# Cross attention's inputs fetched during the recurrence, and the second cross attention's unread products left out

## The diff under test

The context, the mask and the six small tensors of the first cross attention get a home (`EarlyWeights`) that exists before the recurrence: the upper columns of the buffer `dots`, which the recurrence uses for inner products and whose lower 4,096 columns later hold `wo`. The mask and the context are loaded once the last far inner products have been copied out of `dots`, the six tensors once the last far products have read theirs. The first cross attention issues none of these loads, and its `k_spread` and `probsT` lie in the lower columns. SyncE goes there straight to the loads of the scales. In the second cross attention the unread products are gone.

```diff
+EARLY_ROOM = 2 * (T - 32) * B * 16
+class EarlyWeights:
+    NAMES = ("c0_mask_col", "head_rows8", "c0_bias_qk", "c0_w_qk", "c0_wv", "c0_bias_v")
+    def __init__(self, nc, stack, g):
+        s = Section(nc, stack, "early")
+        self.dram = g.dram
+        self.room = s.sb("room", [P, EARLY_ROOM])
+        self.loaded = s.sem("loaded")
+        self.all = 16 * (len(self.NAMES) + 2)
+        end = EARLY_ROOM
+        self.mask, self.ctx = (self.room[:, end - i * B * D:end - (i - 1) * B * D].rearrange("p (b d) -> p b d", b=B) for i in (1, 2))
+        end -= 2 * B * D
...
+        self.lowest = end
+    def load_context(self, sp):
+        sp.dma_start(self.mask, self.dram["c0_mask"].partition_broadcast(P)).then_inc(self.loaded, 16)
+        sp.dma_start(self.ctx, self.dram["ctx_2048"].rearrange("b t d -> t b d")).then_inc(self.loaded, 16)
+    def load_tensors(self, sp):
+        for name, tensor in self.tensors.items():
+            sp.dma_start(tensor, self.dram[name]).then_inc(self.loaded, 16)
...
-        dots = s.sb("dots", [P, LANES, 2, FAR])
+        dots = early.room[:, :].rearrange("p (l c j) -> p l c j", l=LANES, c=2)
...
+                wait_far_laid(sp)
+                early.load_context(sp)
                 far_psum.wait(sp, BLOCKS - 1)
                 far_out.wait(sp, 2 * (BLOCKS - 1))
                 reduced.wait(sp, reduced_before(PER_BLOCK * (BLOCKS - 1) + 6))
                 wo_loaded.rise(sp.dma_start(wo, g.dram["a0_wo"]))
+                far_added.wait(sp, PER_BLOCK * (BLOCKS - 1))
+                early.load_tensors(sp)
...
-        k_spread = s.sb("k_spread", [P, B, PER_BLOCK, S])
+        k_spread = w.room[:, 0:B * PER_BLOCK * S].rearrange("p (n k s) -> p n k s", n=B, k=PER_BLOCK)
...
-        probsT = s.sb("probsT", [P, 2, UNIT_HEADS, 2, T])
+        probsT = w.room[:, B * PER_BLOCK * S:][:, 0:4 * UNIT_HEADS * T].rearrange("p (u h c t) -> p u h c t", u=2, h=UNIT_HEADS, c=2)
...
                 sp.sem_clear(retired)
-                w.load_cross0(sp)
                 sp.wait_ge(w.cross0_loaded, w.cross0_all)
...
-                def unread(bank):
-                    pe.matmul(bank[:, 2 * T:4 * T], g.ident[:, :], bcast(g.ones[:, :], 1, 2), start=True, stop=True)
...
                     if u >= 2:
                         pe.wait_ge(negated, u - 1)
-                    if kv_from_ctx:
-                        unread(p_scores[u % 2][0])
```

More of the change, by code:

```diff
@@ L133, in bcast, with __init__ @@
     return ap.unsqueeze(axis).broadcast_to(shape[:axis] + [count] + shape[axis:])
+class EarlyWeights:
[9 more added lines that the diff above has]
+        end -= 2 * B * D
+        self.tensors = {}
+        for name in self.NAMES:
+            shape = list(g.dram[name].shape)
+            size = int(np.prod(shape[1:]))
+            view = self.room[0:shape[0], end - size:end]
+            self.tensors[name] = view if len(shape) == 2 else view.rearrange("p (a b) -> p a b", a=shape[1])
+            end -= size
+        self.lowest = end
[5 more added lines that the diff above has]
+            sp.dma_start(tensor, self.dram[name]).then_inc(self.loaded, 16)
 class Weights:
-    def __init__(self, nc, stack, g):
+    def __init__(self, nc, stack, g, early):
         s = self.section = Section(nc, stack, "w")
@@ L149, in tensors @@
             return {name: s.sb(name, list(d[name].shape)) for name in names}
-        self.cross0 = tensors(("c0_mask_col", "head_rows8", "c0_bias_qk", "c0_w_qk", "c0_wv", "c0_bias_v"))
-        self.cross0_mask = s.sb("c0_mask", [P, B, D])
-        self.ctx = s.sb("ctx", [P, B, D])
+        self.cross0, self.cross0_mask, self.ctx = early.tensors, early.mask, early.ctx
+        self.cross0_loaded, self.cross0_all, self.room = early.loaded, early.all, early.room[:, 0:early.lowest]
         self.attn1 = tensors(("a1_wq", "a1_wk", "a1_wv", "a1_wo", "a1_bias_qk", "a1_bias_vo", "cos_sin", "head_rows16"))
@@ L156, in __init__ @@
         self.pad_int = s.sb("pad_int", [P, B, T], I32)
-        self.cross0_loaded, self.scales_loaded = s.sem("cross0_loaded"), s.sem("scales_loaded")
+        self.scales_loaded = s.sem("scales_loaded")
         self.attn1_loaded, self.cross1_loaded, self.moe_loaded = (s.sem(f"{k}_loaded") for k in ("attn1", "cross1", "moe"))
@@ L164, in load @@
             sp.dma_start(tensor[:], self.dram[name]).then_inc(loaded, 16)
[L166 to L170, removed]
     def load_layer1(self, sp):
@@ L183, in load_moe, with layer0_attention @@
         self.moe_all = 16 * 4
-def layer0_attention(nc, g):
+def layer0_attention(nc, g, early):
     H, HD = 16, P
@@ L2284, in _ @@
                 dve.wait_ge(constants_set, 3)
-        retired = layer0_attention(nc, g)
+        early = EarlyWeights(nc, st, g)
+        retired = layer0_attention(nc, g, early)
         with ExitStack() as late:
-            w = Weights(nc, late, g)
+            w = Weights(nc, late, g, early)
             with ExitStack() as mid:
```

## What the kernel has to compute

```python
x = x + _L0_attn_ref(_layernorm(x, axis=-1), L0_attn_Wq, ...)      # gated delta recurrence over 128 steps, 16 heads
x = x + _L0_xattn_ref(_layernorm(x, axis=-1), ctx_2048, mask, mask, L0_xattn_Wq, ...)
x = x + _L0_ffn_ref(_layernorm(x, axis=-1), ...)                   # 4-bit weights with scales
x = x + _L1_attn_ref(_layernorm(x, axis=-1), L1_attn_Wqkv, ...)    # causal, 16 heads
x = x + _L1_xattn_ref(_layernorm(x, axis=-1), ctx_2048, ctx_2048, mask_BxS2_if1, L1_xattn_w_q, ...)   # 32 heads
x = x + _L1_ffn_ref(_layernorm(x, axis=-1), ...)                   # 16 experts, top 4, and a shared one

def _L0_xattn_ref(target, source, target_mask, source_mask, Wq, bq, Wk, bk, Wv, bv):   # 16 heads of 8 over 128 channels
    q = jnp.einsum('oc,bct->bot', Wq, target) + bq[None, :, None]
    k = jnp.einsum('oc,bcs->bos', Wk, source) + bk[None, :, None]
    v = jnp.einsum('oc,bcs->bos', Wv, source) + bv[None, :, None]
    dot = jnp.einsum('bhdt,bhds->bhts', q, k) / math.sqrt(HEAD_DIM)
    dot = mask * dot - (1.0 - mask) * NEG
    amap = jax.nn.softmax(dot, axis=-1) * mask
    return jnp.einsum('bhts,bhds->bhdt', amap, v).reshape(b, HEADS * HEAD_DIM, t)
```

## The kernel as it stood

| what | before |
|---|---|
| time, median of three runs | 744.67 us |
| time of the profiled execution | 735.7 us |
| its span on the slowest core (core 3) | 733.8 us |
| spans of the eight cores | 726.8 to 733.8 us |
| mean granted TensorE clock by core | 0.836 to 0.855 |
| TensorE busy | 611.7 us (83%) |
| VectorE busy | 404.4 us (55%) |
| ScalarE busy | 279.3 us (38%) |
| GpSimd busy | 212.4 us (29%) |
| first cross attention's block begins | 378.4 us |
| its loads issued | 378.6 to 382.2 us |
| second cross attention's scores begin | 574.5 us |

### One profiled run, no edit

The page is one execution under the profiler, slowest core; times in us unless marked ns, Lnnn a source line. Parts: engine busy times, 40 slices in busy tenths (PEclk is TensorE's granted clock), DMA queues, the critical chain, the costliest instruction groups (busy, mean ns, idle before and its releaser), DMA issues. The chain is left out here.

```text
span 733.8 us, 10810 instructions; the slowest of 8 cores (726.8 to 733.8 us)
## 1 busy us (share of the span) xinstructions
PE 611.7 (83%) x3708; PEld 435.5 (59%) x3708; DVE 404.4 (55%) x1272; ACT 279.3 (38%) x790; POOL 212.4 (29%) x343
## 2 busy tenths in 40 slices
PE   2999998777888878987668979699787896299997
PEld 1777775545646646755455545588545553277775
DVE  3686666578787798679323575311364673332222
ACT  1665564514613723533305566311061662111110
POOL 0133445855676597252010660000101000000000
PEclk9999998698577798578695798799868999599999
DMA  5334441656212212123019700492000000000000
GB/s 119 112 116 148 130 150 45 136 88 145 88 57 87 87 59 87 58 82 119 1 40 138 201 1 2 188 335 80 1 1 1 1 2 9 19 0 1 1 0 15
DMA packets 29072, 54.06 MB, mean 74 GB/s; under 512 B 17973, under 2 KB 19895, under 8 KB 27960
## 3 DMA queue, kind: packets, MB, share of 16 engines
q1 hardware_dynamic: 29018, 53.37, 25.5%
HBM read 50.47 MB, written 1.44 MB: 71 GB/s over the span
## 5 line engine op out<-in xcount | busy, mean ns | idle before, releaser
L534 DVE SCALAR_TENSOR_TENSOR a_acc<-bank,a_scalars,a_acc 128x254 f32<-128x254 f32 (+2 forms) x144 | 59.2, 471 | 30.9 <-ACT a_acc L955 30.6
L1117 PE MATMUL bank<-a_xnT,a_wbuf 128*128 128x256 f32 x320 | 74.1, 388 | 0.0
L1117 PEld LDWEIGHTS bank<-a_xnT,a_wbuf 128*128 128x128 f32 x320 | 61.7, 195 | 9.7 <-issue 1.5
L1153 PEld LDWEIGHTS bank<-a_head,a_beta 128*128 128x128 f32 x256 | 43.6, 250 | 5.3 <-DVE a_head L706 4.0
L2123 DVE TENSOR_TENSOR e_hidden<-e_gated,bank 128x256 f32<-128x256 f32 x28 | 11.8, 421 | 63.3 <-PE bank L2184 63.3
L1153 PE MATMUL bank<-a_head,a_beta 128*128 128x128 f32 (+3 forms) x256 | 42.7, 324 | 1.6 <-DVE a_head L706 1.6
L2139 ACT ACTIVATE e_gated<-bank 128x256 f32<-128x256 f32 x28 | 10.8, 384 | 73.6 <-PE bank L2176 71.4
L769 POOL TENSOR_TENSOR a_head<-a_head,a_beta 128x256 f32<-128x256 f32 x16 | 12.9, 807 | 78.1 <-ACT a_head L973 78.1
L2190 PE MATMUL bank<-g_moe_down,e_hidden 128*128 128x256 f32 x112 | 31.4, 404 | 0.5 <-DVE e_hidden L2123 0.5
L1192 PE MATMUL bank<-a_spread_near,a_xn 64*128 64x128 f32 (+1 forms) x128 | 26.5, 508 | 5.9 <-ACT a_xn L1014 5.0
L2176 PE MATMUL bank<-e_xnT,w_moe_gate 128*128 128x256 f32 x112 | 30.7, 398 | 0.0
(11 more groups left out here) (319 smaller groups left out, 1475.4 us busy)
## 6 DMA issues: line engine op xcount, KB each, us to landing
a_rows<-near_groups SPq DMA_DIRECT2D x30, 512.0 KB, 3.8
a_wbuf<-in_a_w SPq DMA_DIRECT2D x16, 640.0 KB, 5.1
w_moe_gate<-in_e_wg SPq DMA_DIRECT2D x1, 3584.0 KB, 12.7
w_moe_up<-in_e_wu SPq DMA_DIRECT2D x1, 3584.0 KB, 23.1
g_moe_down<-in_e_wd SPq DMA_DIRECT2D x1, 3584.0 KB, 33.1
a_far_dots<-in_m_codes SPq DMA_DIRECT2D x8, 384.0 KB, 5.9
w_moe_gate<-in_m_scales SPq DMA_DIRECT2D x24, 128.0 KB, 9.2
a_dots<-in_a_wo SPq DMA_DIRECT2D x1, 2048.0 KB, 7.5
```

What stands on the lines that cost most here:

```text
L534: conv_step.rise(dve.scalar_tensor_tensor(acc[p][:, c, :, late:], bank[:, :, 0:T - late], scalar(h, 4 * c + j), acc[p][:, c, :, late:], AL ...
L1117: ins = pe.matmul(o, w[:, c, i * P:(i + 1) * P], xnT[:, c, :], start=(c == 0), stop=(c == KT - 1))
L1153: return pe.matmul(o, centring, rhs, start=first, stop=last)
```

## On the chip

Slower: a run takes 1.0% more time than it did.

The kernel became slower: 749.36 us, the median of ten runs, against 743.83 us, the median of ten runs of the kernel before. The ratio is 1.0104, with a 95% interval of 1.0085 to 1.0122, so about 7.7 us were lost. I had forecast 12 us less. In some executions the cores of one die show a lower granted clock than the others and take some per cent longer; the ratios leave these out, so 1.0104 is more than the two medians give, and where too few are left I give single times and read the trace core by core.

What follows compares the result with a forecast made beforehand. The prediction took a transfer wait to bound the start of the first cross attention, and TensorE the second cross attention. Gains of 9 + 3 = 12 us from 744.67 us gave about 732 us, range 718 to 744 us.

Steps and rivals of the forecast that it cites:

- At the same clock the 16 units would lose up to 9 us: Second cross attention, TensorE the limit: a unit takes 2.41 us, VectorE needs 1.74; without the unread product up to 9 us less.
- Only the first five units would run at half clock, costing 5 us, and eleven faster ones give back 6; with that, 3 us less for this part: Second cross attention: five units with gaps at 3.4 us cost 5 us, eleven give back 6; 3 us less was counted.
- the case that I had put down as the strongest on the other side: Second cross attention: half clock throughout, 16 units at 3.4 us for 2.41 cost 16 us; kernel about 752 us.
- The early start would take 6.2 us from the path, and the full clock 3 us from the projections: After the last product with wo: TensorE's 7.07 us wait shrinks by 6.2; projections at clock 1.0 counted 3 us less.
- The loop behind the projections would gain or lose nothing: First cross attention's loop behind the projections: nothing counted for it, as its opening has gaps of its own.
- those 9 us: Start of the first cross attention: the gain from the earlier start and the faster projections, 9 us in all.
- The loads would cost nothing: The early loads, under 1 MB beside the 2 MB of wo: 20 us of slack, so no cost.

## Afterwards

### Why the prediction was wrong

The main cause of the loss is TensorE's clock in the second cross attention. Without the unread products the pipeline's opening leaves TensorE idle between its first units (busy 3.46 of 5 us), the granted clock falls from 1.00 (2.4 GHz) to 0.50 (1.2 GHz), and the units alone don't bring it back: it stayed at 0.50 for 51.2 us on core 3, and in a stretch of 48.5 us of these TensorE was busy for 48.15. The part took 57.0 us for 42.6 on the same core. With the products left out and nothing else changed the kernel took 753.88 us, 1.58% more than before; with the early loads and the products kept it took 736.59 us, 0.59% less.

Point by point:

- **At the same clock the 16 units would lose up to 9 us.** Right in size as far as it was run. With the products kept only for the first four units the clock stayed at 1.00, a unit took 1.78 us for 2.41, and the part 35.7 us for 42.6.
- **Only the first five units would run at half clock, costing 5 us, and eleven faster ones give back 6; with that, 3 us less for this part.** This step failed and turned the sign: all sixteen units ran at half clock, and the part took 14.4 us more. I took the half-clock stretch of layer 1's attention for the length of such a stretch. But that part has eight units and is over by then; its trace shows its like units at half clock and no recovery before the last scores. Read so, it says that the loop doesn't get the clock back, and the case that I had put down as the strongest on the other side, 16 units at 3.4 us and 16 us more, was the likely one. Its 3.4 us was misread, too: it adds up products that overlap, and from one unit's scores to the next one's it was 3.20 us at half clock. Sixteen units at 3.20 us for 2.41 make 12.6 us; the other 1.8 us of the 14.4 I have not traced.
- **The early start would take 6.2 us from the path, and the full clock 3 us from the projections.** Right at that point: the first scores came 10.3 us earlier.
- **The loop behind the projections would gain or lose nothing**, that is, it would only be shifted by those 9 us. This failed by size: on core 3 5.6 us were left at the end of the part, 3.6 us as the median of eight cores, and about 4.4 us in the kernel's time. VectorE's widening of the first sample's reciprocals, 0.28 us by itself, ended only when GpSimd's twelve multiplications of the feed-forward weights were done, and the units behind it waited. Those multiplications start when the scales have landed, and on core 3 these came 5.8 us earlier (GpSimd began at 405.0 us for 410.8), which is the gain there to 0.2 us. Widening four units later shortened the part to 66.8 to 69.5 us, from 80.7 to 83.2 us. Unread products that held the clock at 1.00 in the opening did not shorten it (80.6 to 83.2 us), but they took up nearly all the time that the clock gave.
- **The loads would cost nothing.** Nearly. The recurrence's last product with wo ended at 380.2 us after and at 378.1 us before, as the median of eight cores, and with the early loads alone at 380.0; but the cores of the kernel before spread from 373.6 to 382.7 us, so this is open.

One thing more stays open. In the kernel before, and in the one with the products left out alone, a widening waited for no more than the multiplication under way on 15 of 16 cores. In the five kernels with the early loads and the widening at its old step it waited for all that were left, on 40 of 40 cores. These five have buffers in new places, but in them it also comes earlier in the row, with 7.7 to 12.8 us of multiplications left for 2.0 to 5.5. So the change itself may have lengthened this wait, by the new places or by the earlier start; no run tells the two apart.

The Trainium skill, "SBUF — State Buffer", section "Who interferes with whom", says that GpSimd and VectorE share a pair of ports, that a tensor_scalar can go into a mode that needs both of VectorE's pairs, and that of two such instructions the one that comes second is blocked while the first holds the shared pair, for the whole instruction. The trace agrees on the block. On seven cores of the kernel before it agrees on its length too, with waits of 0.5 to 2.1 us beside multiplications of about 2.0 us. After the change it goes further: the wait was not for the one multiplication under way, but for all four in the row (8.06 us on core 3), and for 10.67 us in the run with the filled opening.

The Trainium skill, "TensorE: Matmul & The Clock Gate", section "What's actually happening", says that the clock follows how busy TensorE has been and that "activity releases the throttle". By that rule the busy units would have had the clock back soon. This trace does not bear that out, with 48.15 of 48.50 us busy at clock 0.50; with the unread product back in each unit from the fifth on, the clock returned 5.9 us behind the first of them on six cores, and 14.1 us on two.

### What to carry to other kernels

A product that nothing reads may be what holds TensorE's clock: before it is removed, ask where the engine will have gaps and whether the work behind them can bring the clock back, and try to keep it just for the units in which the pipeline fills. When a stage is made to start earlier, look for the engine in its middle whose end does not move with it; here GpSimd's, which sat off the chain and stopped VectorE all the same. A blocked instruction shows as a long one and not as a wait, so compare the longest of a line with its median (10,669 and 283 ns in the run with the filled opening). A row from a shorter loop shows that a state occurs, not how long it lasts. And one core's trace is one case: core 3 was the exception among the cores of the kernel before, and only the other seven show it.

### What the runs showed of the hardware

- The same loop holds the clock when it has it and does not regain it when it has lost it: units without the product ran at 1.00 with TensorE busy 24.50 of 26.00 us, and at 0.50 with TensorE busy 48.15 of 48.50 us. On all sixteen cores of the two kernels without the products the clock came back only behind the last scores. What it is in the unread product that brings the clock back was not tried.
- Another filled loop did regain it with no unread product: in the first cross attention of the kernel after, core 3, the clock was 0.50 from 391 to 405 us, with TensorE busy for all 14.00 us, and 1.00 from 415 to 425 us. What sets the two loops apart was not tried.
- A VectorE tensor_scalar of 128x128 in SBUF that comes while GpSimd runs multiplications back to back waits: 5.4, 8.1, 10.7 and 10.8 us as the longest on core 3 before, after, with the filled opening and with the early loads alone, each time for the last of them, and 0.5 to 2.1 us on the seven other cores before, for the one under way. It took 0.28 us when it came behind GpSimd's end. VectorE's reads of scores from PSUM went on beside GpSimd at 0.42 us each.
